# A graph attention layer and routed experts on one core: the loop of TensorE in the message stage, turned by part of a turn

**Trace summary.** How to read it: one execution, slowest core, us unless ns; L and a number is a source line. 1 busy time by engine, 2 the same in 40 slices (tenths; PEclk the granted TensorE clock), 3 DMA queues, 4 the chain that set the end, 5 groups by cost and what they waited for, 6 DMA issues and landing times. The chain is left out here.

```text
span 1829.7 us, 39132 instructions
## 1 busy us (share of the span) xinstructions
PE 1487.2 (81%) x8645; PEld 1210.6 (66%) x8646; DVE 1301.9 (71%) x3464; ACT 446.3 (24%) x1664; POOL 1082.5 (59%) x1196
## 2 busy tenths in 40 slices
PE   1899964888889798789889787888785995699996
PEld 1788843666667676667767666767665885466664
DVE  5566645878878787778878786878775997555553
ACT  0112122222222222223223232323232331122221
POOL 3000006777777777777777777777745884544442
PEclk9999986999999999989999898999996555799998
DMA  4344416888888888888888888888866996633331
GB/s 144 114 129 134 131 63 194 244 242 244 239 245 260 244 242 254 254 249 250 256 252 263 250 254 247 258 258 273 237 180 200 275 275 238 197 123 119 123 117 46
DMA packets 137808, 380.30 MB, mean 208 GB/s; under 512 B 23504, under 2 KB 27602, under 8 KB 137132
## 3 DMA queue, kind: packets, MB, share of 16 engines
q0 software_dynamic: 76608, 252.16, 47.4%
q1 hardware_dynamic: 53036, 95.10, 16.1%
q10 hardware_dynamic: 7776, 28.32, 4.4%
HBM read 323.47 MB, written 54.70 MB: 207 GB/s over the span
## 5 line engine op out<-in xcount | busy, mean ns | idle before, releaser
L811 PE MATMUL msg_ps_sum<-msg_message,msg_hot 128*128 128x260 f32 x3328 | 837.9, 406 | 143.2 <-DVE msg_message L676 61.2
L632 POOL DMA_INDIRECT msg_rows<-node_table,msg_index x840 | 801.7, 954 | 239.7 <-issue 226.1
L811 PEld LDWEIGHTS msg_ps_sum<-msg_message,msg_hot 128*128 128x128 f32 x3328 | 645.3, 200 | 255.8 <-issue 157.7
L676 DVE TENSOR_TENSOR msg_message<-msg_rows,msg_ps_chain 128x2048 f32<-128x2048 f32 x208 | 473.0, 2274 | 0.0
L725 ACT COPY msg_stage<-logit 128x48 bf16 x848 | 194.4, 231 | 133.7 <-issue 65.1
L658 DVE TENSOR_SCALAR msg_hot<-lane,step_dst 128x128 f32<-128x128 f32 x856 | 192.0, 296 | 0.0
L266 PE MATMUL nod_ps_v<-proj,nod_xT 128*128 128x264 f32 x784 | 185.9, 391 | 0.0
L731 ACT ACTIVATE msg_ps_chain<-msg_z 128x32 f32<-128x32 f32 x210 | 42.2, 201 | 504.5 <-DVE msg_z L670 458.3
L266 PEld LDWEIGHTS nod_ps_v<-proj,nod_xT 128*128 128x128 f32 x784 | 147.8, 194 | 23.5
L796 PEld LDWEIGHTS msg_ps_chain<-msg_stage,msg_hotT 128*128 128x128 bf16 x2544 | 91.0, 96 | 99.1 <-issue 65.6
L796 PE MATMUL msg_ps_chain<-msg_stage,msg_hotT 128*128 128x16 bf16 x2544 | 95.6, 170 | 56.4 <-ACT msg_stage L725 48.7
(11 more groups left out here) (182 smaller groups left out, 1376.4 us busy)
## 6 DMA issues: line engine op xcount, KB each, us to landing
msg_dst_wide<-dst_rows ACTq DMA_DIRECT2D x54, 512.0 KB, 5.9
msg_rows<-node_table,msg_index POOLq DMA_INDIRECT x840, 4.3
node_table<-nod_row SPq DMA_DIRECT2D x49, 260.0 KB, 2.1
sums<-msg_out SPq DMA_DIRECT2D x49, 260.0 KB, 4.1
upd_agg<-sums SPq DMA_DIRECT2D x49, 260.0 KB, 3.8
x_rows<-upd_row SPq DMA_DIRECT2D x49, 257.0 KB, 4.0
nod_xt<-in_x SPq DMA_DIRECT2D x48, 256.0 KB, 2.7
upd_xt<-in_x SPq DMA_DIRECT2D x48, 256.0 KB, 4.4
```

The lines of the kernel that those rows point to most:

```text
L632: pool.indirect_dma_start(out=rows[:, r, j], out_offset=None, in_=table, in_offset=bass.IndirectOffsetOnAxis(ap=index[:, r, j:j + 1], axis ...
L676: dve.tensor_tensor(message[:, b, :, 0:D].rearrange("p g (h f) -> p g h f", h=H), rows[:, q, :, 0:D].rearrange("p g (h f) -> p g h f", h=H ...
L811: ins = pe.matmul(ps_sum[:, half * BANK:][:, bass.ds(at, SUM // 2)], hot[:, q, j], message[:, q % 2, j, half * (SUM // 2):(half + 1) * (SU ...
```

**Starting point.**

| what | value |
|---|---|
| median of three runs | 1823.48 us (1819.61 to 1824.7) |
| the profiled execution, its own time | 1831.48 us |
| span of its profile | 1829.7 us |
| TensorE busy, matmul | 1487.2 us (81%) |
| VectorE busy | 1301.9 us (71%) |
| GpSimd busy | 1082.5 us (59%) |
| ScalarE busy | 446.3 us (24%) |
| gathers of the message stage (L632) | 840 of 954 ns, 801.7 us |
| sums of the message stage (L811) | 3328 of 406 ns, 837.9 us |

**Reference program.**

```python
# xn = layernorm(x); el, er: per node and head, from projections of xn
e = el[src] + er[dst]
e = jnp.where(e >= 0, e, NEG_SLOPE * e)
exp_e = jnp.exp(e - e_max[dst])
a = exp_e / jnp.maximum(denom[dst], 1e-16)
msg = feat_v[src] * a[:, :, None]
rst = jax.ops.segment_sum(msg, dst, num_segments=N)
# x = x + rst; then x = x + expert(layernorm(x)), the expert with the largest router logit
```

**Change tried.** A turn of TensorE's loop was: sums of group g, at every fourth turn the load of the next control word, spread of group g + 4. It is now: at every fourth turn the load of the control word, spread of group g + 3, sums of group g. Three groups instead of four are spread ahead of the loop, and the load of the first word moves into the first turn. The sequence of spreads, loads and sums is otherwise the same, but the end of the loop's body lies at another place in it, and the last spread (group 211) and the last word are no longer there.

```diff
             word_now = pe.alloc_register("word_now")
-            load_word(0)
             open_block()
-            for g in range(S):
+            for g in range(S - 1):
                 spread(g, g % 2, g)
 
             def one_pass(k):
                 for q in range(U):
                     g = U * k + q
+                    if q % WG == 0:
+                        load_word(U // WG * k + q // WG)
+                    spread(g + S - 1, (q + S - 1) % 2, (q + S - 1) % S)
                     accumulate(g, q)
-                    if q % WG == WG - 1:
-                        load_word(U // WG * k + q // WG + 1)
-                    spread(g + S, q % 2, q % S)
 
             one_pass(0)
             looped(pe, None, 1, NPASS, one_pass)
```

**Estimate beforehand.** GpSimd's gathers were taken to set the message stage's pace, not TensorE. About 5 us of TensorE time saved, mostly hidden by GpSimd, left 1 to 2 us saved in all: 1822 us, range 1814 to 1829 us.

**After the run.** The kernel now needs 0.84% more time.

The kernel became slower: 1836.94 us (median of 9 runs, 1827.05 to 1848.39) against 1823.43 us before in the same series, a ratio of 1.0084 with a 95% interval from 1.0059 to 1.0109. The medians differ by 13.5 us, and the ratio makes it some 15 us; the prediction was 1822 us, with a range from 1814 to 1829.

A forecast was written before the change was run, and what follows sets the result against it.

The forecast's parts named there:

- the price of a pass end: TensorE's loop, message stage: jump overlaps the 1.30 us staging wait, saving 12 times about 0.4 us, or 5 us.
- the idle gap at a pass end: TensorE, before the next sums at 795.94: 5.33 us of idleness, taken to be mostly the jump.
- The reasoning on the order itself: TensorE's loop: back edge follows the sums, work order unchanged; 0 to 0.8 us less per pass end near a block boundary.
- the prediction counted 12: TensorE's message loop: the back edge comes 12 times, each worth about 0.4 us.
- would hide most of it and only the tail could show it: Message stage: GpSimd hides most of TensorE's 5 us; tail from 1352.5 to about 1380.1 us; 1 to 2 us saved.
- The 2.1 us that GpSimd had waited in 800 us: GpSimd, 500 to 1300 us: only 2.1 us waiting for an index, so TensorE is not the limit there.
- The strongest way to a slower kernel: Spread waits for jump, VectorE's logits start 1 to 1.5 us later, 12 times: about 1838 us; slower by over 0.3%: 0.12.
- The missing last spread: End of TensorE's message loop: the last spread, 0.45 us, goes away, but it ran beside the last store.

**Why the prediction was wrong.**

The prediction forecast no change, 1822 us; the kernel took 1836.94 us against 1823.43 us, 0.84% more by the ratio of the runs. The main cause of the outcome is where TensorE's loop came to lie in memory: its first instructions stand just ahead of the end of a 16 KB block, so that each of the 11 jumps back fetches two blocks one after the other. The second fetch holds TensorE's sequencer for 2.7 to 4.8 us, 39.2 us in all. With 30 idle instructions ahead of it, which change nothing but the place, the same rotated loop took 1818.99 us, 0.9992 of the kernel before (0.9969 to 1.0015); with two of them, on the same chip, it took 1841.91 us. The loop of before, its order untouched, lost in the same way when 223 idle instructions put it just ahead of a block's end: 1858.91 us, and 1.1% less, by the ratio to the kernel before, with 30 more of them.

- **The step that failed is the price of a pass end.** The prediction put the jump ahead of the spread (12 small products that carry the destinations' logits to the edges), let it overlap the wait for staging (ScalarE's copy of those logits), and reckoned that this "leaves 0 to 0.8 us for a pass end with a block boundary near it and nothing for others", a gain of some 5 us of TensorE time. The term was a loss of 27.5 us: from the last sums to the next ones a jump took 7.6 us instead of 5.1. The prediction took the idle gap at a pass end for the jump, which was right (3.7 to 6.3 us of branch before, 4.0 to 5.1 after), but took it as a fixed price that only changes its place. It left out that what lies behind a jump has to be fetched too, and that taking one spread and one load out of the code ahead of the loop moves the loop in memory.
- **The reasoning on the order itself held.** With the 30 idle instructions, and so without a second fetch, a jump of the rotated loop cost 4.5 us against 5.1 in the kernel before, 0.7 us less, where the prediction had about 0.4 on average; these are one profile of each. No more came of that than a ratio of 0.9992, which cannot be told from none.
- **There are 11 jumps, where the prediction counted 12.** A loop of twelve passes jumps back eleven times; a small slip, and the 11 extra packets show it.
- **That GpSimd, whose gathers set the pace, would hide most of it and only the tail could show it, held in part.** Of 27.5 us that TensorE stood still longer, 14.7 us came through to the stage. The first eight jumps cost the gathers nothing: up to 1120 us each started within 2 us of its time before. TensorE's sums meanwhile fell behind until the eight groups of gathered rows were full, and behind the ninth and the tenth jump the gathers lost 6 and 4 us. GpSimd's waits for an index grew from 5.5 to 16.5 us, and its last gather ended 11.2 us later; the tail from there to the last sums grew by 4.9 us, from 25.0 to 29.9. The 2.1 us that GpSimd had waited in 800 us said that TensorE kept up, and not by how much. With two idle instructions ahead of the loop GpSimd waited 19.8 us for an index, with 30 of them 0.2 us.
- **The strongest way to a slower kernel that the prediction saw named a time, 1838 us, close to the measured one, but by another path; that is luck.** It had the spread, which now waits for the jump, delay VectorE's logits. VectorE's waits for the spread were 16.8 us before and 18.2 us after; they were 21.0 us with the 30 idle instructions, where the spread waits for the jump too and no time was lost. What grew were VectorE's waits for TensorE's sums, which free the message buffers, from 86.9 to 109.8 us; they were 71.8 us with the 30 instructions.
- **The missing last spread** brought nothing that could be seen, as forecast: the first transfer of the next stage is issued 3.9 us behind the last sums' end in either kernel (1381.44 after 1377.50 us, 1397.52 after 1393.66).

The part of TensorE's loss that did not come through, 12.8 us, is put down to waits that it had to spare: those for messages fell from 61.2 to 41.2 us. No run of its own shows this.

**What to carry to other kernels.**

The long loop of TensorE paid here for its jump back in fetched instructions, and how much depended on where its head lay in memory; an edit ahead of the loop moves it. When a reordering changes the time against all reckoning, count the instruction packets on the page: as many more as there are jumps were the mark of the second fetch here. Then move the loop by a few idle instructions before anything is said of the order, or the order will be blamed, or praised, for its place. Look at the last passes too, not only at the first: here eight buffered groups hid the loss of eight jumps.

**What the runs showed of the hardware.**

- A jump back of TensorE's loop in the message stage (about 14 packets of instructions a pass before, 15 after) costs 3.6 to 6.3 us in the kernels before and after and in four kernels with idle instructions put in. The short loops of the same engine, in the node and update stages, jump at the same line in 0.2 us. The view of line 75 in the kernel after (least, median and most in ns) has both:

```profile
L75 PEldq COMPARE_BRANCH  x37: 76/208/5122, 83.4 to 1798.2; - x37
```

- The Trainium skill, in "Runtime: NRT & Kernel Launch", section "Instruction fetch mechanics", calls such a wait "an ifetch stall" and names it as one reason why control flow at run time is dear. These runs agree: a jump took 4.4 us on average in the kernel after. With the head of the loop 2 or 4 instructions ahead of a block's end, counted by the records between the jump and the second gap, a second wait of 2.7 to 4.8 us followed it.
- After a long wait TensorE ran at a lower clock. The sums behind the fifth jump took 5.29 us before, after 5.33 us of idleness (790.61 to 795.94 us), and 6.25 us in the kernel after, where TensorE stood idle for 8.06 us ahead of the spread (at 799.08 us), while the next group took 3.75 us in either kernel. The granted clock was 0.70 and 0.59 in those stretches, between the two levels of 1.2 and 2.4 GHz, and 1.00 in the next group of either kernel. All sums together were busy 842.1 us after and 837.9 us before.
- Increments of an unused semaphore are not free: they follow one another every 0.15 us, and with 110 of them ahead of it TensorE's first product came at 21.52 us instead of 14.88.
